# Keeping updates and modulated features in PSUM, and applying a second layer norm on ScalarE, in a fused transformer block

**Trace summary.** One profiled execution on the slowest core, in us unless ns is written; L12 is line 12 of the kernel. 1 busy time (PEld: TensorE's weight loads), 2 busy tenths in 40 slices (PEclk: granted clock), 3 DMA queues, 4 the chain that ended last, 5 costly groups with the idle time before them and its releaser, 6 DMA issues.

```text
span 793.6 us, 14397 instructions
## 1 busy us (share of the span) xinstructions
PE 686.8 (87%) x4020; PEld 567.8 (72%) x4020; DVE 642.4 (81%) x1914; ACT 357.2 (45%) x1214; POOL 246.9 (31%) x327
## 2 busy tenths in 40 slices
PE   3165975879999999999999999999999999998986
PEld 0065763667787777777787878787877777787765
DVE  5899557457888888888888888888888888888774
ACT  1122123544646464646464646464646464645331
POOL 1666011122333333333333232323232323233222
PEclk9655686989999999999999999999999999999998
DMA  7442000110000000000000000000000000000001
GB/s 236 156 119 95 1 0 1 34 34 0 17 18 18 17 18 18 17 18 17 19 15 20 15 20 15 20 15 20 17 17 21 14 21 14 21 16 21 14 8 26
DMA packets 23316, 23.83 MB, mean 30 GB/s; under 512 B 2736, under 2 KB 20928, under 8 KB 23232
## 3 DMA queue, kind: packets, MB, share of 16 engines
q1 hardware_dynamic: 23296, 23.59, 9.9%
HBM read 18.78 MB, written 4.80 MB: 30 GB/s over the span
## 4 chain that ended last, share of the span: by engine, by line
PE 61%; DVE 18%; issue 9%; ACT 6%; POOL 2%; DMA 1%; DVEq 1%; SPq 0%; POOLq 0%; ACTq 0%
PE ps L513 18%; PE ps L515 16%; PE ps L514 16%; DVE pT_l L1452 2%; PE ps L682 2%; ACT probs L1010 2%; DMA both<-in_L_wmod_dram 1%; DVE nmax L1442 1%; PE ps L544 1%; PE ps L704 1%; PE ps L666 1%; ACT hf L972 1%; POOL rs L455 1%; PE ps L760 1%; DVE prod L1539 1%
## 5 line engine op out<-in xcount | busy, mean ns | idle before, releaser
L513 PE MATMUL ps<-wgu_h,fh 128*128 128x512 f32 x320 | 134.9, 421 | 0.3 <-DVE shared L1530 0.3
L515 PE MATMUL ps<-wgu_h,fl 128*128 128x512 f32 x320 | 127.3, 398 | 0.0
L514 PE MATMUL ps<-wgu_l,fh 128*128 128x512 f32 x320 | 126.9, 397 | 0.0
L1010 ACT ACTIVATE probs<-ps,nmax 128x130 f32<-128x130 f32 x256 | 90.7, 369 | 52.6 <-DVE nmax L1442 52.6
L1047 ACT ACTIVATE both<-ps 128x256 f32<-128x256 f32 x160 | 59.1, 379 | 69.0 <-PE ps L515 69.0
L1539 DVE SCALAR_TENSOR_TENSOR prod<-both,w,ps 128x128 f32<-128x128 f32 x256 | 77.5, 344 | 9.9
L466 POOL TENSOR_TENSOR both<-both,prod 128x256 f32<-128x256 f32 x64 | 47.1, 736 | 107.3 <-DVE prod L1539 107.3
L1526 DVE SCALAR_TENSOR_TENSOR both<-both,ps 128x256 f32<-128x256 f32 x160 | 66.0, 412 | 7.8 <-ACT both L1047 5.2
L515 PEld LDWEIGHTS ps<-wgu_h,fl 128*128 128x128 f32 x320 | 60.8, 190 | 14.0
L513 PEld LDWEIGHTS ps<-wgu_h,fh 128*128 128x128 f32 x320 | 61.1, 191 | 9.7 <-DVE prod L1539 0.6
L514 PEld LDWEIGHTS ps<-wgu_l,fh 128*128 128x128 f32 x320 | 61.3, 192 | 8.0
(11 more groups left out here) (272 smaller groups left out, 2026.9 us busy)
## 6 DMA issues: line engine op xcount, KB each, us to landing
x<-in_L_attn_x_dram SPq DMA_DIRECT2D x4, 1024.0 KB, 7.8
out_dram<-x SPq DMA_DIRECT2D x32, 128.0 KB, 1.7
gate_a<-gates SPq DMA_DIRECT2D x16, 128.0 KB, 2.9
gate_f<-gates SPq DMA_DIRECT2D x16, 128.0 KB, 3.1
both<-in_L_wmod_dram SPq DMA_DIRECT2D x3, 512.0 KB, 7.2
both<-in_L_attn_Wo_dram SPq DMA_DIRECT2D x4, 256.0 KB, 3.8
both<-in_L_ffn_w_gate_dram SPq DMA_DIRECT2D x2, 512.0 KB, 3.7
both<-in_L_ffn_w_up_dram SPq DMA_DIRECT2D x2, 512.0 KB, 3.8
```

The costliest lines, as they stand in the source:

```text
L513: pe.matmul(out_, lh, rh, start=start, stop=False, **kw)
L514: pe.matmul(out_, lh, rl, start=False, stop=False, **kw)
L515: return pe.matmul(out_, ll, rh, start=False, stop=stop, **kw)
L1010: ins = act.activation(probs[:, h, :], ps[:, A0 + g % 3, NK * s:NK * s + NK], ACT.Exp, bias=nmax[:, h:h + 1], accum_out=psums[:, h:h + 1])
```

**Old kernel.**

| | before |
|---|---|
| time, median of 3 | 794.77 us (793.58 to 796.08) |
| profiled execution: time and span | 793.6 us |
| PE busy (TensorE matmul) | 686.8 us, 87% |
| DVE busy (VectorE) | 642.4 us, 81% |
| ACT busy (ScalarE) | 357.2 us, 45% |
| POOL busy (GpSimd) | 246.9 us, 31% |
| granted TensorE clock, 200 to 700 us | 1.00 in four bodies looked at |
| one body of 39 us (239 to 278 us) | PE 37.47, DVE 33.78, ACT 20.79, POOL 12.50 us busy |

**Reference program.**

```python
mod = (silu(c) @ wmod).reshape(16, 6, 1, 256)          # one set of modulations for each sample
sa, ca, ga, sb, cb, gb = (mod[:, i] for i in range(6))
ga, gb = floor_at_a_quarter(ga), floor_at_a_quarter(gb)
h = layernorm(x) * (1 + ca) + sa
x = x + ga * attention(h)            # 16 heads, 4 key heads, rotary; far keys pooled by 64
h = layernorm(x) * (1 + cb) + sb
x = x + gb * ffn(h)
# ffn: top 4 of 128 experts by softmax(h @ w_router); each expert is a mixture of the same 8
# gated blocks silu(h @ gate_k) * (h @ up_k); one projection down, plus a shared expert
```

**Modification.** Four things are done. The products of gate and update (attention and feed-forward) are written back to PSUM instead of SBUF. The modulated features of both norms are written back to PSUM in place, and the high and low parts are taken from there; for that, two waits of TensorE move from "modulated" to "low part taken" (`hf_ready` to `h_lo`, `f_hf` to `f_lo`). The second norm is applied by ScalarE as scale times x plus bias, and GpSimd computes the bias (two more small operations). The statistics of a sample's first tile are taken at the end of the body before, those of the second tile at the head of the body, and ScalarE's application of the norm stands at the head of its body and behind the features of the first tile.

```diff
-        hf2 = stage[1][:, 768:1024].rearrange("p (h n) -> p h n", h=2)
+        hf2 = ps[:, FM, 0:D].rearrange("p (h n) -> p h n", h=2)
 gpsimd:
-            def ln2(n):
+            def ln2(n, u):
                 gp.wait_ge(S["f_var"], n + 1)
-                gp.tensor_tensor(veps[:], mv[:, 1:2], leps[:], ALU.add).then_inc(S["f_veps"], 1)
+                gp.tensor_tensor(mneg[:, u:u + 1], mv[u][:, 0:1], minus1[:], ALU.mult)
+                gp.tensor_tensor(veps[:], mv[u][:, 1:2], leps[:], ALU.add).then_inc(S["f_veps"], 1)
                 gp.wait_ge(S["f_veps"], n + 1)
-                gp.tensor_tensor(rs2[:], veps[:], mhalf[:, 0:1], ALU.pow).then_inc(S["f_rs"], 1)
+                gp.tensor_tensor(rs2[:, u:u + 1], veps[:], mhalf[:, 0:1], ALU.pow).then_inc(S["f_rs"], 1)
+                gp.wait_ge(S["f_rs"], n + 1)
+                gp.tensor_tensor(nmr[:, u:u + 1], mneg[:, u:u + 1], rs2[:, u:u + 1], ALU.mult).then_inc(S["f_nmr"], 1)
 (body: ln2(m1) at the head and ln2(m2) before mix_sum(m0, 1, 4) become
  ln2(m2, 1) at the head and ln2(2 * b, 0) behind mix_sum(m1, 0, 2))
 tensor:
             def probs_T(b, t, s, more=True):
...
-                        pe.wait_ge(S["hf_ready"], b + 2)
+                        pe.wait_ge(S["h_lo"], b + 2)
             def f_inner_T(n, u):
                 pe.wait_ge(S["mixed_ready"], n + 1)
                 if real(n + 2):
-                    pe.wait_ge(S["f_hf"], n + 3)
+                    pe.wait_ge(S["f_lo"], n + 3)
 scalar:
             def hidden(b):
...
-                    ins = act.activation(hf[:, h, :], ps[:, A3, P * h:P * h + P], ACT.Identity,
+                    ins = act.activation(ps[:, A3, P * h:P * h + P], ps[:, A3, P * h:P * h + P], ACT.Identity,
...
-                act.copy(hh[:], hf[:]).then_inc(S["h_hi"], 1)
+                act.copy(hh[:], ps[:, A3, 0:D].rearrange("p (h n) -> p h n", h=2)).then_inc(S["h_hi"], 1)
+            def f_normed(n, u):
+                act.wait_ge(S["f_nmr"], n + 1)
+                act.activation(xh2, x[:, n, :], ACT.Identity, bias=nmr[:, u:u + 1], scale=rs2[:, u:u + 1]
+                               ).then_inc(S["f_xh"], 1)
             def f_hidden(n, u):
...
-                    ins = act.activation(hf2[:, h, :], ps[:, FM, P * h:P * h + P], ACT.Identity,
+                    ins = act.activation(ps[:, FM, P * h:P * h + P], ps[:, FM, P * h:P * h + P], ACT.Identity,
 (body: f_normed(m1, 0) at the head, f_normed(m2, 1) behind f_hidden(m1, 0))
 vector:
             def split_h(b):
-                ve.tensor_tensor(hl[:], hf[:], hh[:].bitcast(F32), ALU.subtract).then_inc(S["h_lo"], 1)
+                ve.tensor_tensor(hl[:], ps[:, A3, 0:D].rearrange("p (h n) -> p h n", h=2), hh[:].bitcast(F32),
+                                 ALU.subtract).then_inc(S["h_lo"], 1)
             def add_attention(b):
-                ve.tensor_tensor(upd[:, 0, :], ps[:, AO, 0:D], gate_a[:], ALU.mult).then_inc(S["upd_ready"], 1)
+                ve.tensor_tensor(ps[:, AO, 0:D], ps[:, AO, 0:D], gate_a[:], ALU.mult).then_inc(S["upd_ready"], 1)
...
-                ve.tensor_tensor(x[:, 2 * b + 1, :], x[:, 2 * b + 1, :], upd[:, 0, :], ALU.add
+                ve.tensor_tensor(x[:, 2 * b + 1, :], x[:, 2 * b + 1, :], ps[:, AO, 0:D], ALU.add
-            def f_norm(n, f, u):
-                if u == 0:
+            def f_stats(n, f, u):
+                if u:
                     ve.wait_ge(S["x_mid"], f + 1)
-                    ve.tensor_scalar(mod_f[:], modT[:, f, 4:8], 1.0, None, ALU.mult)
+                    ve.tensor_scalar(mod_f[:], modT[:, f, 4:8], 1.0, None, ALU.mult).then_inc(S["mod_f_ready"], 1)
+                else:
+                    carrier(S["x_first"], f + 1)
                 ve.bn_stats(bst[:], x[:, n, :]).then_inc(S["f_bn"], 1)
+            def f_aggr(n, u):
                 carrier(S["f_bn"], n + 1)
-                ve.bn_aggr(mv[:], bst[:]).then_inc(S["f_var"], 1)
-                ve.wait_ge(S["f_rs"], n + 1)
-                ve.wait_ge(S["f_var"], n + 1)
-                ve.tensor_scalar(xh2, x[:, n, :], mv[:, 0:1], rs2[:, 0:1], ALU.subtract, ALU.mult
-                                 ).then_inc(S["f_xh"], 1)
+                ve.bn_aggr(mv[u][:], bst[:]).then_inc(S["f_var"], 1)
             def f_add(n, f, u):
-                ve.tensor_tensor(updf[:], ps[:, FM, 0:D], gate_f[:], ALU.mult).then_inc(S["updf_ready"], 1)
+                ve.tensor_tensor(ps[:, FM, 0:D], ps[:, FM, 0:D], gate_f[:], ALU.mult).then_inc(S["updf_ready"], 1)
...
-                ve.tensor_tensor(x[:, n, :], x[:, n, :], updf[:], ALU.add).then_inc(S["x_done"], 1)
+                ve.tensor_tensor(x[:, n, :], x[:, n, :], ps[:, FM, 0:D], ALU.add).then_inc(S["x_done"], 1)
 (body: f_norm(m1) stood behind maxima(b, 2) and f_norm(m2) behind split_probs(b, 1, 0);
  now f_stats and f_aggr of m2 stand at the head, f_stats(2 * b) and f_aggr(2 * b) before and
  behind f_add(m0), near the end)
```

More of the change, by code:

```diff
@@ L112, in build @@
         xh = sb("xh", [P, D])
-        hf = sb("hf", [P, 2, P])
         hh = sb("hh", [P, 2, P], F32R)
@@ L148, in build @@
         leps = sb("leps", [P, 1])
-        mv = sb("mv", [P, 2])
+        mv2 = sb("mv", [P, 2, 2])
+        mv = [mv2[:, u] for u in range(2)]
         veps = sb("veps", [P, 1])
-        rs2 = sb("rs2", [P, 1])
+        rs2 = sb("rs2", [P, 2])
+        nmr = sb("nmr", [P, 2])
+        mneg = sb("mneg", [P, 2])
+        minus1 = sb("minus1", [P, 1])
         fh2, fl2 = sb("fh", [P, 2, 2, P], F32R), sb("fl", [P, 2, 2, P], F32R)
@@ L218, in build @@
         q_rot kT_ps qT_ps kpz kT_hi kT_lo qT_hi qT_lo s_ps nmax_ready exp_done rinv_ready p_ready pT_ps
-        pT_hi pT_lo o_ps oT_hi_r oT_lo_r pp_ps ppT_ready y_ps upd_ready x_mid f_bn f_var f_veps f_rs f_xh
+        pT_hi pT_lo o_ps oT_hi_r oT_lo_r pp_ps ppT_ready y_ps upd_ready x_mid f_bn f_var f_veps f_rs f_nmr x_first mod_f_ready f_xh
         f_hT_ps f_hf f_hi f_lo l_ps lg_ready top_ready nm_ready take_ready rest_ready ex_ready coef_ready
@@ L402, in _ @@
             gp.memset(leps[:], LN_EPS)
+            gp.memset(minus1[:], -1.0)
             gp.memset(mhalf[:], -0.5).then_inc(S["const_done"], 1)
@@ L476, in body @@
                 m0, m1, m2 = 2 * b - 3, 2 * b - 2, 2 * b - 1
-                if real(m1):
-                    ln2(m1)
+                if real(m2):
+                    ln2(m2, 1)
                 if back:
@@ L488, in body @@
                     mix_sum(m0, 1, 3)
-                if real(m2):
-                    ln2(m2)
                 if real(m0):
@@ L494, in body @@
                     mix_sum(m1, 0, 2)
+                if back:
+                    ln2(2 * b, 0)
+                if real(m1):
                     mix_sum(m1, 0, 3)
@@ L1025, in pooled @@
                 act.copy(ppT[:], ps[0:NP * H, AO, 256:384]).then_inc(S["ppT_ready"], 1)
+            def f_normed(n, u):
+                act.wait_ge(S["f_nmr"], n + 1)
+                act.activation(xh2, x[:, n, :], ACT.Identity, bias=nmr[:, u:u + 1], scale=rs2[:, u:u + 1]
+                               ).then_inc(S["f_xh"], 1)
             def f_hidden(n, u):
                 act.wait_ge(S["f_hT_ps"], n + 1)
+                if not u:
+                    act.wait_ge(S["mod_f_ready"], n // 2 + 1)
                 for h in range(2):
-                    ins = act.activation(hf2[:, h, :], ps[:, FM, P * h:P * h + P], ACT.Identity,
+                    ins = act.activation(ps[:, FM, P * h:P * h + P], ps[:, FM, P * h:P * h + P], ACT.Identity,
                                          bias=mod_f[:, 2 + h:3 + h], scale=mod_f[:, h:h + 1])
@@ L1061, in body @@
                     z_exp()
+                if real(m1):
+                    f_normed(m1, 0)
                 if back:
@@ L1074, in body @@
                     f_hidden(m1, 0)
+                if real(m2):
+                    f_normed(m2, 1)
                 if first:
@@ L1462, in add_first @@
                 ve.wait_ge(S["row_ld"], 48 * b + 48)
-                ve.tensor_tensor(x[:, 2 * b, :], x[:, 2 * b, :], first_upd, ALU.add)
+                ve.tensor_tensor(x[:, 2 * b, :], x[:, 2 * b, :], first_upd, ALU.add).then_inc(S["x_first"], 1)
             def add_attention(b):
@@ L1566, in body @@
                     z_max()
+                if real(m2):
+                    f_stats(m2, b - 1, 1)
+                    f_aggr(m2, 1)
                 if front:
@@ L1579, in body @@
                     maxima(b, 2)
-                if real(m1):
-                    f_norm(m1, b - 1, 0)
-                if back:
                     maxima(b, 3)
@@ L1629, in body @@
                     split_probs(b, 1, 0)
-                if real(m2):
-                    f_norm(m2, b - 1, 1)
                 if front:
@@ L1656, in body @@
                     f_coefficients(m2)
+                if back:
+                    f_stats(2 * b, b, 0)
                 if real(m0):
                     f_add(m0, b - 2, 1)
+                if back:
+                    f_aggr(2 * b, 0)
```

**Forecast.** TensorE was taken as the floor, busy about 37.5 of 39 us a body, waiting mostly for VectorE. Net 0.9 us over 15 bodies is 13 us, plus 1 us in the tail: 794.8 - 14 = about 781 us, range 771 to 791.

**After the run.** The edit cost 1.1% of the run time.

The changed kernel takes 803.54 us, the median of 4 runs from 800.78 to 804.65; the kernel before, run beside it, 794.17 us. The ratio is 1.0114, with a 95% interval from 1.0091 to 1.0138: the change makes the kernel 9.4 us slower. (The profiled execution after took 800.78 us with a span of 799.0 us. The 793.6 us in the table of before is the span; where both are on record, an execution's time is 1.7 to 1.9 us above its span.)

The account below looks back on a forecast made before the run.

Parts of the forecast that it names:

- That the new wait would cost at most a few tenths of a us in the second half of a body: TensorE's inner transposes, now following the low part of the next tile's features: at most a few tenths, second half.
- net gain of 0.9 us a body: Loop body: 0.8 us of an old TensorE wait, little of another's 0.28 us, less the new wait; 13 us over 15 bodies.
- That 0.8 us of an old wait would be won: TensorE's 0.9 us wait a body for the inner transposes' low part: 0.8 won by shortening VectorE's 1.83 us subtract.
- the 12 us of the forecast: The forecast's 0.8 us a body from TensorE's old wait for the inner transposes' low part, counted over 15 bodies.
- What VectorE gets back: VectorE: about 2.9 us a body from shorter adds and subtracts, 3.1 us from the second norm; together 6 us.
- The way to the other side: Shared bank makes TensorE wait 1.5 us a body for two low parts, exponentials delayed: about 803 us; slower had 0.07.
- Its second half: ScalarE's two added operations delay the exponentials; part of the route to about 803 us, no separate size given.
- the 1 us that was forecast for it: The tail without attention, outside the loop: the change should give 1 us there.

**Why the prediction was wrong.**

Forecast were 781 us, 14 us faster; measured were 803.5 us, 9.4 us slower than the kernel before beside it. The main cause is one wait of TensorE. The modulated features of a tile lie in a PSUM bank that TensorE overwrites next with the inner transposes (its transposes of an earlier tile's expert results). Before, ScalarE moved the features to SBUF and the bank was free. Now they stay in the bank until VectorE has taken their low part from there (the features less the high part that ScalarE copies), and the inner transposes wait for that: 17.1 us in 20 waits over ten bodies, 0.86 us twice in a body, where no such wait stood before. With the features of the second tile of a sample in SBUF and the early wait, the otherwise changed kernel took 785.1 us; with the same data in SBUF and the late wait, 801.0 us. The wait in the second half of a body alone is worth 16 us. The loss goes without undoing any other part of the change: with the inner transposes moved behind the next block of products, and all the rest as changed, the kernel took 796.3 us.

- *That the new wait would cost at most a few tenths of a us in the second half of a body* is the step that failed most. It cost 1.07 us in the body looked at, and 0.64 us in the first half, for which the prediction had put nothing. The prediction gives no working for this bound; its net gain of 0.9 us a body, from 0.8 us plus little less a few tenths, adds up only if the new wait costs next to nothing. The trace of the kernel before already showed the lag. There the inner transposes of the second half began at 465.24 us,

```profile
465.24 0.27 PE L729 MATMUL ps<-tab,both 128*128 128x128 f32 x1
```

  and the low part of those features was done at 466.78 us, 1.5 us later, which did no harm as long as nothing waited for it. The time that VectorE got back did not bring it forward by that much: VectorE works in a fixed order, and ahead of that low part stand operations that need ScalarE and TensorE of the same body. After the change VectorE waited 1.30 us for the high part of the keys in the place where the norm had stood, and four groups of its operations waited 52.1 us in ten bodies, against 0.2 us before. Of the 6 us a body that it got back about 5 us turned up as waiting.
- *That 0.8 us of an old wait would be won* failed too. In the first half of a body TensorE used to wait 0.9 us for VectorE's low part of the transposed expert results, behind a subtract of 1.83 us. That wait went (9.0 us in ten bodies before, none after), but TensorE now stands still for 0.64 us a little earlier in the same half, for the subtract itself. With the features of both tiles in SBUF the kernel took 788.7 us, and the old wait was back at 8.3 us in ten bodies although VectorE had neither the norm nor the long adds; with only the second tile's in SBUF it took 785.1 us. So the first tile's features in PSUM, short subtract and late wait together, are worth 3.6 us and not the 12 us of the forecast; the intervals of these two runs just overlap.
- *What VectorE gets back* was said to be 6 us a body. By the single operations this held: the adds went from 1201 to 422 ns and the subtracts from 1123 to 421 ns, and the norm's 0.63 us of work and 0.93 us of waiting a tile left VectorE. That an operand in PSUM frees VectorE from GpSimd held too. In the kernel before, GpSimd's scaling of the probabilities and VectorE's subtract overlapped:

```profile
444.27 1.90 POOL L448 TENSOR_TENSOR probs<-probs,rinv 128x1024 f32<-128x1024 f32 x1
```

  The subtract began at 444.62 us and ended at 446.45 us, 0.28 us behind GpSimd. After the change both overlap again and the subtract takes 0.42 us:

```profile
448.06 1.90 POOL L452 TENSOR_TENSOR probs<-probs,rinv 128x1024 f32<-128x1024 f32 x1
```

```profile
448.35 0.42 DVE L1508 TENSOR_TENSOR fl<-ps,fh 128x256 fp32r<-128x256 f32 x1
```

  The Trainium skill, page "SBUF — State Buffer", section "Who interferes with whom", says that a VectorE instruction with two SBUF inputs contends with a GpSimd instruction that reads SBUF and that one with at most one SBUF input, outside the modes that use both port pairs, does not; the trace agrees, 1.83 us against 0.42 us. With the features back in SBUF the subtract averaged 1121 ns again.
- *The way to the other side* that the prediction named was 1.5 us a body of TensorE's waiting for the two low parts and about 803 us; 1.71 us a body and 803.5 us were measured. It had the right mechanism and was given, with every other way of being slower, a chance of 0.07. How 1.5 us makes 803 us is not worked out there, so that the times agree to half a us is in part luck. Its second half, ScalarE's added operations delaying the exponentials, counts little: 0.23 us a body.

In the loop the sum closes. TensorE's listed waits are 0.75 us longer a body (24.6 us in ten bodies against 17.1), and twelve bodies took 9.0 us longer (483.0 against 474.0 us). Outside the loop it does not: the medians differ by 9.4 us, the spans of the two profiled executions by 5.4. The stretch behind it took 83.8 us in the profiled execution, against 86.8 before, with a granted clock of 0.98 against 0.94; other variants of the changed kernel took 83.5 to 86.0 us there, so neither this gain nor the 1 us that was forecast for it is shown. What the change does well is worth 9.5 us: with the second tile's features in SBUF and the early wait the kernel took 785.1 us, against 794.6 us of the kernel before.

**What to carry to other kernels.**

Leaving data in a shared buffer lengthens the time for which it is taken. Before moving an operand, look for the next writer of that buffer, and read from the trace when the last reader finishes and when the writer comes: a lag that harmed nobody becomes a wait. Follow the path of the last reader through every engine's order; time that an engine saves shortens this path only where that engine, and not one it waits for, sets the pace. Half of such a change can be right: here the adds and the first tile's features belong in PSUM, and the second tile's do not as long as the order stays.

**What was not expected of the hardware.**

- A wait can cost more than itself. The kernel before with the late wait as its only change took 848.1 us, 53.5 us more, and a body of its loop grew by 4.0 us, of which listed waits explain 2.7. In the body looked at TensorE was idle for 2.15 us; the granted clock read 1.00 until 467.5 us, 0.3 us behind the end of that wait, and 0.50 from 468 to 471 us, with products of 512 columns 0.43 us apart instead of 0.23. This followed the long wait in seven of nine bodies; in two, after waits of 2.16 us, the clock stayed at 1.00, so the length of the wait alone does not decide it. The mean clock from 300 to 700 us was 0.97 against 1.00. By an estimate that is 12 us lost in 400 us, or 1.3 us a body, about what the waits leave unexplained. In the changed kernel, with waits of up to 1.1 us, the granted clock stayed at 1.00 in the loop. The Trainium skill, page "TensorE: Matmul & The Clock Gate", section "HAM oscillation — how this bites in real kernels", describes such losses for waits on DMA; here a wait on VectorE did it.
- ScalarE takes 601 ns to apply the norm to 128x256 from SBUF with scale and bias for each partition, and 385 ns for the tanh of the same size from PSUM with constants. Its modulation of 128x128, written to PSUM in place, took 432 ns, and to SBUF 453 ns before.
